# Packed gate and up words of a 4-bit feed-forward, held in two copies instead of eight

## What was changed

Channel 4 p + kt now lies on partition p. A word row is loaded to two partitions instead of eight, once instead of for each kt; partition p takes four nibbles of its word, one for each kt, with a column of shifts per kt. The unpacking of a part is four operations with contiguous words instead of one. The transposes of x and the one-hot matrix are read with stride 4 to give the same order of channels. The down weights are unpacked as before.

```diff
-def replicated(rows):
-    return rows.unsqueeze(1).broadcast_to([rows.shape[0], PACK, rows.shape[1]])
+def replicated(rows, times):
+    return rows.unsqueeze(1).broadcast_to([rows.shape[0], times, rows.shape[1]])
...
-    q_gu = sb("q_gu", [P, KT, 2 * FF], U32)
+    q_gu = sb("q_gu", [P, 2 * FF], U32)
+    shift_gu = sb("shift_gu", [P, KT], U32)
...
+            sp.dma_start(shift_gu[:], dram["shift_gu"]).then_inc(S["ldt"], 16)
             for n in range(3):
-                for kt in range(KT):
-                    for base in (0, FF):
-                        cols = slice(base + cuts[n], base + cuts[n + 1])
-                        sp.dma_start(q_gu[:, kt, cols], replicated(dram["q_gu"][16 * kt:16 * kt + 16, cols]))\
-                            .then_inc(ld_q[n], 16)
+                for base in (0, FF):
+                    cols = slice(base + cuts[n], base + cuts[n + 1])
+                    sp.dma_start(q_gu[:, cols], replicated(dram["q_gu"][:, cols], 2)).then_inc(ld_q[n], 16)
...
-                    ins = nc.tensor.transpose(bank_y(t)[:, kt * P:kt * P + P], x[:, t, kt * P:kt * P + P], ident[:])
+                    ins = nc.tensor.transpose(bank_y(t)[:, kt * P:kt * P + P], x[:, t, kt::KT], ident[:])
...
-                    ins = nc.tensor.matmul(bank_scale[:, kt * P:kt * P + m], hot_gu[0:12, kt * P:kt * P + P],
+                    ins = nc.tensor.matmul(bank_scale[:, kt * P:kt * P + m], hot_gu[0:12, kt::KT],
                                            tab_gu[0:12, lo:lo + m], start=True, stop=True)
-                    zero = nc.tensor.matmul(bank_zero[:, kt * P:kt * P + m], hot_gu[32:36, kt * P:kt * P + P],
+                    zero = nc.tensor.matmul(bank_zero[:, kt * P:kt * P + m], hot_gu[32:36, kt::KT],
                                             tab_gu[32:36, lo:lo + m], start=True, stop=True)
...
-                dve.wait_ge(ld_q[n], 16 * 2 * KT)
+                dve.wait_ge(ld_q[n], 16 * 2)
                 reach(dve, S["dif"], i)
                 reach(dve, S["dn_dif"], f - 1)
-                nc.vector.tensor_scalar(at(nib), q_gu[:, :, lo:lo + m], shift[:], 15, ALU.logical_shift_right,
-                                        ALU.bitwise_and).then_inc(S["nib"], 1)
-                dve.wait_ge(S["nib"], i + 1)
+                for kt in range(KT):
+                    nc.vector.tensor_scalar(nib[:, kt * P:kt * P + m], q_gu[:, lo:lo + m], shift_gu[:, kt:kt + 1], 15,
+                                            ALU.logical_shift_right, ALU.bitwise_and).then_inc(S["nib"], 1)
+                dve.wait_ge(S["nib"], KT * i + KT)
...
+    a["shift_gu"] = (4 * (np.arange(KT) + KT * (np.arange(P).reshape(P, 1) % 2))).astype(np.uint32)
```

More of the change, by code:

```diff
@@ L1161, in _ @@
                 m = width(f)
-                sp.dma_start(q_dn[f][0:m, :], replicated(dram["q_dn"][16 * f:16 * f + m // PACK, :]))\
+                sp.dma_start(q_dn[f][0:m, :], replicated(dram["q_dn"][16 * f:16 * f + m // PACK, :], PACK))\
                     .then_inc(S["ldq_dn"], 16)
@@ L1518, in _ @@
             scale(0)
-            dve.wait_ge(S["ldt"], 16 * 9)
+            dve.wait_ge(S["ldt"], 16 * 10)
             one_hot(nc, dve, S["hot_gu"], idx_gu[:], at_idx[0:36, 0:HID], hot_gu[:], group_gu[:], 4)
```

## The program it belongs to

```python
def _dequant(qw, qz, sc, g_idx):            # W[i,j] = sc[g[i],j] * (wq[i,j] - (zq[g[i],j] + 1))
    shifts = jnp.arange(8, dtype=jnp.uint32) * 4
    wq = qw[:, None, :] >> shifts[None, :, None] & NIB      # word row r holds rows 8 r .. 8 r + 7
    wq = wq.reshape(-1, qw.shape[1]).astype(jnp.float32)
    ...
    return sc[g_idx] * (wq - zq[g_idx])

w_gu = _dequant(qweight_gu, qzeros_gu, scales_gu, g_idx_gu)     # words [64, 2752] -> weights [512, 2752]
inter = jnp.einsum('bsh,hf->bsf', x, w_gu)
gate, up = (inter[..., :INTER], inter[..., INTER:])             # INTER = 1376
h = jax.nn.silu(gate) * up
w_d = _dequant(qweight_down, qzeros_down, scales_down, g_idx_down)
return jnp.einsum('bsf,fh->bsh', h, w_d)
```

## The kernel as it stood

| | before |
|---|---|
| median of 3 runs | 1014.44 us |
| profiled execution: time, span | 1011.63 us, 1009.8 us |
| TensorE matmul busy | 950.9 us (94%) |
| VectorE busy | 805.6 us (80%) |
| ScalarE busy | 589.9 us (58%) |
| GpSimd busy | 306.8 us (30%) |
| DMA bytes | 124.15 MB |
| 930 to 960 us: TensorE, VectorE, GpSimd busy | 28.67, 21.80, 15.91 us of 30 |

### Its profile

How to read it: one execution, slowest core, us unless ns; L and a number is a source line. 1 busy time by engine, 2 the same in 40 slices (tenths; PEclk the granted TensorE clock), 3 DMA queues, 4 the chain that set the end, 5 groups by cost and what they waited for, 6 DMA issues and landing times. The chain is left out here.

```text
span 1009.8 us, 16817 instructions
## 1 busy us (share of the span) xinstructions
PE 950.9 (94%) x4830; PEld 705.6 (70%) x4830; DVE 805.6 (80%) x1131; ACT 589.9 (58%) x1172; POOL 306.8 (30%) x275
## 2 busy tenths in 40 slices
PE   4999789999999999999999999999999979889995
PEld 3666567777777777777777777777777744466663
DVE  5588759888888988988898898888889754667775
ACT  5654457676776777677677677767767512222221
POOL 0100212332333333333324324233332331145543
PEclk9999989999999999999999999999999989989998
DMA  8213244534445344354454444534435154400001
GB/s 286 78 44 105 60 122 151 172 128 154 159 140 170 127 150 161 125 158 153 138 169 129 161 151 132 172 132 148 164 125 167 64 127 135 112 1 1 1 1 42
DMA packets 99893, 124.15 MB, mean 123 GB/s; under 512 B 8231, under 2 KB 76367, under 8 KB 99341
## 3 DMA queue, kind: packets, MB, share of 16 engines
q1 hardware_dynamic: 99853, 123.65, 37.8%
HBM read 122.19 MB, written 1.44 MB: 122 GB/s over the span
## 5 line engine op out<-in xcount | busy, mean ns | idle before, releaser
L41 PE MATMUL bank<-x_hi,m_w_hi 128*128 128x512 f32 x512 | 205.7, 402 | 8.2 <-DVE m_xs L889 4.7
L991 POOL TENSOR_TENSOR m_o_lo<-m_raw_o,m_o_hi 128x512 fp32r<-128x512 f32 x64 | 82.0, 1281 | 422.7 <-DVE m_y_lo L940 416.1
L41 PE MATMUL bank<-x_lo,m_w_hi 128*128 128x512 f32 x512 | 204.5, 399 | 0.0
L41 PE MATMUL bank<-x_hi,m_w_lo 128*128 128x512 f32 x512 | 204.3, 399 | 0.0
L577 DVE SCALAR_TENSOR_TENSOR m_v<-bank,conv_w,m_v 128x510 f32<-128x510 f32 (+2 forms) x192 | 143.3, 746 | 76.1 <-ACT m_v L841 60.4
L798 ACT ACTIVATE m_ex<-csb,ncs_tok 128x256 f32<-128x256 f32 x256 | 127.8, 499 | 11.8 <-DVE m_sc L868 11.8
L41 PEld LDWEIGHTS bank<-x_hi,m_w_hi 128*128 128x128 f32 x512 | 97.2, 190 | 32.9 <-DVE m_xs L889 6.2
L41 PEld LDWEIGHTS bank<-x_hi,m_w_lo 128*128 128x128 f32 x512 | 97.4, 190 | 23.7
L41 PEld LDWEIGHTS bank<-x_lo,m_w_hi 128*128 128x128 f32 x512 | 97.4, 190 | 22.8
L868 DVE TENSOR_TENSOR m_sc<-m_ex,cb 128x1536 f32<-128x1536 f32 x64 | 112.5, 1758 | 0.0
L41 PE MATMUL bank<-m_o_hi,m_y_hi 128*128 128x512 f32 x256 | 106.8, 417 | 0.5 <-DVE m_y_lo L940 0.5
(11 more groups left out here) (195 smaller groups left out, 1733.5 us busy)
## 6 DMA issues: line engine op xcount, KB each, us to landing
raw_main<-in_w_main SPq DMA_DIRECT2D x64, 512.0 KB, 5.9
csb<-cs_rows SPq DMA_DIRECT2D x64, 512.0 KB, 3.7
csb<-cs_rows SPq DMA_DIRECT2D x64, 256.0 KB, 5.3
m_raw_o<-in_w_out SPq DMA_DIRECT2D x64, 256.0 KB, 5.9
raw<-in_w_side SPq DMA_DIRECT2D x17, 256.0 KB, 2.7
a_q_gu<-in_q_gu SPq DMA_DIRECT2D x8, 256.0 KB, 5.3
k_t<-in_q_dn SPq DMA_DIRECT2D x8, 256.0 KB
a_q_gu<-in_q_gu SPq DMA_DIRECT2D x8, 240.0 KB, 6.7
```

What stands on the lines that cost most here:

```text
L41: ins = nc.tensor.matmul(out, w, x, start=first and n == 0, stop=last and n == len(pairs) - 1, skip_group_check=extra)
L991: nc.gpsimd.tensor_tensor(o_lo[:, uj % 2, :], raw_o[:, uj % 2, :], o_hi[:, uj % 2, :].bitcast(F32), ALU.subtract).then_inc(S["o_lo"], 1)
```

## On the chip

Run time stayed within half a per cent, up by 0.21%.

The changed kernel takes 1016.15 us (median of 20 runs, 1014.18 to 1016.77), the kernel before in the same rounds 1013.9 us: a ratio of 1.0021, 95% interval 1.0014 to 1.0027, so about 2.2 us slower.

The account below looks back on a forecast made before the run. The prediction took TensorE as nearly full in the feed-forward iterations; 3.6 us gained, against about 0.3 us each for two unpackings and up to 0.5 us for transposes, was put at net 2.4 us: 1012.0 us, range 1008.8 to 1017.5.

Parts of the forecast that it names:

- the down unpacking would start ahead of GpSimd's low part: Feed-forward loop: VectorE's down-weight unpacking starts before GpSimd's low part, as in the first iteration, taking 0.48 us instead of 1.55.
- TensorE's 0.45 us stop: Each feed-forward iteration: TensorE's wait before the scale gather for VectorE's dequantized down weight, forecast to end in about eight iterations.
- gains 3.6 us over eight iterations: Feed-forward loop: the gain forecast from ending TensorE's 0.45 us stop in about eight iterations, 3.6 us.
- 0.3 us of added unpacking: Gate and up parts: four overlapped 128x128 unpackings replacing one of 128x512 were estimated to take 0.3 us more per part.
- about 0.2 us of slack: VectorE's step between GpSimd's low part and the down unpacking: about 0.2 us of slack waiting for TensorE.
- The size of four operations: Each gate or up part: four small unpackings instead of one large, estimated at 0.3 us more per part.
- The estimate for one small operation: VectorE: one 128x128 unpacking estimated at 280 ns, from 414 ns for 384 columns and 480 ns for 512.
- The costs beside the loop: Before the loop is steady: about 0.3 us each for two unpackings, and up to 0.5 us for strided transposes.
- The terms as stated: Whole kernel: 3.6 us gained, against about 0.3 us each for two unpackings and up to 0.5 us for transposes.
- The rival named: Feed-forward loop: down unpacking still loses to GpSimd, 0.3 us enters all ten iterations, 1018 us; slower by over 0.2%, chance 0.23.
- Strided transposes, up to 0.5 us: Transposes read with a stride under the new channel order: a cost of up to 0.5 us.
- nobody waited for the word loads: Loads of packed weight words: three quarters are removed, and since nothing waited for them this gains nothing.

## Review

### Why the prediction was wrong

The main cause of the loss: the unpacking of the even part (the gate weights of the tile after the next, unpacked behind the down weights) now meets GpSimd. Its four operations take 0.87 us when GpSimd is quiet and 2.76 us in the changed kernel, because two of GpSimd's instructions of 1.3 us hold them. A steady iteration grows from 10.50 to 10.72 us, which is 1.5 us over the loop; the kernel lost 2.2 us (1013.9 to 1016.15 us). With GpSimd made to wait until these four operations had ended, and nothing else changed, a steady iteration took 10.38 us and the changed kernel 1013.66 us, no different from the 1014.21 us of the kernel before in the same rounds.

- **That the down unpacking would start ahead of GpSimd's low part and take 0.48 us instead of 1.55: right.** In the eight iterations that read their words from the reused key tile it takes 477 to 484 ns. The delay of the odd part (the up weights of the next tile, unpacked between the gate and the up product), meant as a cost, does move GpSimd's start behind it.
- **That this ends TensorE's 0.45 us stop and gains 3.6 us over eight iterations: the step that failed.** The loop did not gain; its seven steady iterations from the second on lost 1.54 us. The stop's size was right, and the reason too: with ScalarE rounding the hidden units h ahead of the odd part in the kernel before, and GpSimd in the same order, the down unpacking was free, no product was delayed, an iteration took 10.02 us and the kernel 1009.23 us, a gain of 5 us (ratio 0.9957, the kernel before 1014.21 us in the same rounds). But the prediction let 0.3 us of added unpacking hide in about 0.2 us of slack and followed the rest only to VectorE's next operation. TensorE waits for the same product: the gather of the down scales uses the banks of the odd part. It had hardly any slack: in the trace before it begins 0.14 us after the end of that product (940.83 + 0.69 to 941.66), and with four operations again 0.14 us after it. With four operations in the odd parts alone, TensorE's 0.45 us stop was replaced by one of 0.40 us ahead of that gather (0.77 us in the changed kernel), iterations took 10.40 us, and the kernel 1013.81 us against 1013.24: nothing gained.
- **That the even part's four operations cost nothing on the path: tacitly assumed, wrong.** With the down unpacking free, the even part's unpacking comes 1.61 us behind the start of GpSimd's low part of the odd part instead of 2.95 us, and so moves from between GpSimd's instructions to under them. Where the even parts alone had four operations, the down unpacking stayed late, they took 0.87 us and the kernel 1012.78 us against 1013.24: no loss. The first gain makes the collision, so odd and even together cost 2 us that neither costs alone. VectorE's idle 2.14 us before the gate product could have taken part of it, but ScalarE rounds the even part ahead of the tanh, and the gate product waits for the tanh.
- **The size of four operations: 0.3 us more was forecast, 0.39 to 0.45 us measured** (0.87 to 0.93 us against 0.48). The estimate for one small operation, 280 ns, was right: 278 ns.
- **The costs beside the loop, 0.3 us each for two unpackings and up to 0.5 us for the transposes: about right in sum.** In the traces the part ahead of the loop adds 0.65 us and the first iteration 0.63. The first iteration stayed at 11.13 us with GpSimd made to wait, so this is not the collision; it also took 10.73 us with four operations in the even parts alone and 11.79 us with h rounded first in the kernel before, both with one operation for its odd part, so what it owes to the added operations is not settled. (The terms as stated leave 2.5 us gained, not 2.4.)
- **The rival named, that the down unpacking still loses to GpSimd (1018 us): did not happen.** Its sign came true by another way. That 1016.15 us lies inside the forecast range, 1008.8 to 1017.5 us, is luck: nothing in the range stood for the collision.
- **Strided transposes, up to 0.5 us: about right, not settled.** Their weight loads rose from 140 to 212 ns. With the new layout but one unpacking operation the kernel took 1014.48 us against 1013.24 (ratio 1.0010, interval 1.0001 to 1.0019); stages of its profile account for about 0.4 us, and where the rest comes from stays open. With four operations on the old layout the loss was there without any strided read: 1015.64 us, ratio 1.0018.
- **That nobody waited for the word loads: right.** A quarter of their bytes and 6 transfers instead of 24 brought no gain.

On the hold itself, the Trainium skill ("GPSIMD Engine Reference", section "1. Specifications") says that GpSimd's SBUF interfaces are shared with VectorE, with contention for VectorE's instructions in a 2-port perf mode or with two SBUF inputs. The traces agree as far as they go: an unpacking (one SBUF input, 128x512 in 0.48 us) is held until GpSimd's instruction ends, while the subtraction with one PSUM input takes 0.69 us with GpSimd busy or not. No trace names an instruction's mode, so that the unpacking runs in a 2-port mode is not shown.

### What to carry to other kernels

Where two engines hold each other, a delay of 0.4 us can free one operation and push the next under the other engine's work: follow the new order through a whole iteration, every instruction against the other engine's, before counting a stop as ended. When a stop of the bottleneck goes, look for the next thing that it waits for with less slack than the delay just added; here it was a gather that shares PSUM banks with the delayed part. If the hold is the cause, reorder the engine that holds (the hidden units rounded ahead of the odd part: 5 us gained) rather than the one that is held.

### What the runs showed of the hardware

- Of a 4-bit unpacking on VectorE and a low part on GpSimd, the one that begins first goes through: the down unpacking took 0.48 us with a start 0.23 us ahead of GpSimd's instruction, 1.55 us with a start 0.04 us behind it and 1.57 us with the same start to the 0.01 us. GpSimd pays too: its low part took 1.41 us behind that unpacking, against 1.30 us for the even part's in the same loop.
- One long operation is held by one GpSimd instruction, four short ones by two: 1.33 us for a single even unpacking under GpSimd's work, 2.76 us for four.
- Small operations overlap little on VectorE: one of 128x128 words takes about 278 ns and four take 0.87 us, against 0.48 us for one of 128x512.
